# Unrolling every engine's tile loop, with 79 and 39 routed tiles instead of 80 and 40

## The edit

The bound on the routed tiles is no longer rounded so that the number of tiles is even: layer 0 has 79 routed tiles (95 with the shared expert's) and layer 1 has 39. All turns of all stages that use `skewed` are written as straight code on every engine. PE reads the experts' numbers two at a time, in the turn in which a tile with an even number enters. In the attention stage of layer 0 the copy of the folded values B0 to a buffer of their own (vals, by POOL, once for four tiles), which gave the matmul an address that does not depend on the loop's register, goes, and the matmul reads B0 itself.

```diff
-        bound = (B * T * top + experts * (P - 1)) // P
-        self.tiles = bound + (bound + dense * NT) % 2
+        self.tiles = (B * T * top + experts * (P - 1)) // P
...
-def skewed(eng, n, depth, unroll, turn, pause_at=None, pause=None, begin=None):
-    def items(q, s):
-        return [(q * unroll + (s - d), (s - d) % unroll, q + (s - d) // unroll) for d in range(depth + 1)]
-
-    def some(j):
-        return [x if 0 <= x[0] < n else None for x in items(0, j)]
-    peeled = max(depth + 2, unroll)
-    peeled += (n - peeled) % unroll
-    cut = peeled if pause_at is None else peeled + max(pause_at - peeled, 0) // unroll * unroll
-    for j in range(peeled):
-        if j == pause_at:
-            pause()
-        turn(some(j))
-
-    def loop(start, stop):
-        if stop > start:
-            with eng.Fori(0, (stop - start) // unroll) as i:
-                if begin:
-                    begin(i * unroll + start)
-                for u in range(unroll):
-                    turn(items(i, start + u), *((u,) if begin else ()))
-    loop(peeled, cut)
-    if pause_at is not None and pause_at >= peeled:
-        pause()
-    loop(cut, n)
-    for j in range(n, n + depth):
-        turn(some(j))
+def skewed(n, depth, turn, pause_at=None, pause=None):
+    def item(t):
+        return (t, t, t // TPB) if 0 <= t < n else None
+    for j in range(n + depth):
+        if j == pause_at:
+            pause()
+        turn([item(j - d) for d in range(depth + 1)])
...
-                        if r == 0:
-                            pool.wait_ge(s_o, t)
-                            nc.gpsimd.tensor_copy(vals[:, :, :], g.B0[:, b, :, :]).then_inc(s_vals, 1)
...
-                            last = nc.tensor.matmul(y_ps[rows, c * P:(c + 1) * P], vals[:, a, :],
+                            last = nc.tensor.matmul(y_ps[rows, c * P:(c + 1) * P], g.B0[:, b, a, :],
                                                     eT[:, r % 2, a, :], start=False, stop=True, skip_group_check=True)
...
-                def fetch(first):
-                    for k, e in enumerate(experts(first - DEPTH, U + DEPTH - 1)):
-                        loaded[k - DEPTH] = e
-
-                def expert(item, u, lag):
-                    return experts(item[0], 1)[0] if u is None else loaded[u - lag]
-
-                def turn(items, u=None):
+                def turn(items):
                     enter, mid, hidden, leave = items
-                    e_mid = expert(mid, u, 1) if mid else None
-                    e_leave = expert(leave, u, DEPTH) if leave else None
+                    e_mid = loaded[mid[0]] if mid else None
+                    e_leave = loaded[leave[0]] if leave else None
+                    if enter and enter[0] % 2 == 0:
+                        pair = range(enter[0], min(enter[0] + 2, N))
+                        loaded.update(zip(pair, experts(enter[0], len(pair))))
```

More of the change, by code:

```diff
@@ L946, in stage_tiles0 @@
         eT = sb("eT", [P, 2, PAIRS, P])
-        vals = sb("vals", [P, PAIRS, 2 * D0])
         y = sb("y", [P, 2, C])
@@ L954, in stage_tiles0 @@
         l_ps = x_ps[:, C:C + E]
-        s_bq, s_vals = sem("bq"), sem("vals")
+        s_bq = sem("bq")
         s_q, s_qe, s_sc, s_mx, s_sub, s_ex, s_den, s_rd, s_nrm, s_tr, s_ev, s_o, s_y, s_ye, s_wp, s_bias, s_x = (sem(n) for n in (
@@ L960, in stage_tiles0 @@
         s_xn, s_xt, s_xe, s_lg, s_lo = (sem(n) for n in ("xn", "x_transposed", "xT", "logits", "logits_out"))
-        D, U = 4, TPB
+        D = 4
         with nc.Block() as block:
@@ L969, in turn @@
                     sp.dma_start(g.rows[MOE0.name][bass.ds(first_row, P), :], xn[:, r % 2, :]).then_inc(s_stored[r % 2], 16)
-                skewed(sp, NT, 0, 2, turn)
+                skewed(NT, 0, turn)
                 for k in range(2):
@@ L996, in turn @@
                         softmax_scale(nc, ex, rden, s_nrm, r % 2)
-                skewed(pool, NT, D, U, turn)
+                skewed(NT, D, turn)
             @block.tensor
@@ L1062, in turn @@
                         pe.wait_ge(s_ev, 2 * t + 2)
-                        pe.wait_ge(s_vals, b + 1)
                         for a in range(PAIRS):
@@ L1066, in turn @@
                             rows = slice(2 * D0 * q, 2 * D0 * (q + 1))
-                            last = nc.tensor.matmul(y_ps[rows, c * P:(c + 1) * P], vals[:, a, :],
+                            last = nc.tensor.matmul(y_ps[rows, c * P:(c + 1) * P], g.B0[:, b, a, :],
                                                     eT[:, r % 2, a, :], start=False, stop=True, skip_group_check=True)
                         last.then_inc(s_o, 1)
-                skewed(pe, NT, D, U, turn)
+                skewed(NT, D, turn)
             @block.scalar
@@ L1117, in turn @@
                             .then_inc(s_ye, 1)
-                skewed(act, NT, D, U, turn)
+                skewed(NT, D, turn)
             @block.vector
@@ L1152, in turn @@
                         softmax_sum(nc, dve, ex, den, rden, s_den, s_rd, t, r % 2)
-                skewed(dve, NT, D, U, turn)
+                skewed(NT, D, turn)
 def stage_tiles1(nc, g, wr, weights):
@@ L1185, in stage_tiles1 @@
         s_got, s_dense = [sem(f"got{k}") for k in range(R)], [sem(f"dense{k}") for k in range(R)]
-        D, U = 5, TPB
+        D = 5
         with nc.Block() as block:
@@ L1205, in turn @@
                         sp.dma_start(g.sums[bass.ds(first_row, P), :], norm.x[:, r % 2, :]).then_inc(s_kept[r % 2], 16)
-                skewed(sp, NT, D, U, turn)
+                skewed(NT, D, turn)
                 for k in range(2):
@@ L1729, in stage_experts @@
 def stage_experts(nc, g, m, weights, loads_of_weights, gate_first, out=None):
-    I, R, U = m.inter, 4, 8
+    I, R = m.inter, 4
     DEPTH = 3
@@ L1835, in _ @@
                 if not add_up:
-                    skewed(sp, N, LAG, U, turn, first, routed)
+                    skewed(N, LAG, turn, first, routed)
                 for k in range(R):
-                    sp.wait_ge(s_out[k], 16 * (N // R))
+                    sp.wait_ge(s_out[k], 16 * len(range(k, N, R)))
                 if add_up:
@@ L1912, in turn @@
                         last.then_inc(s_ht, 1)
-                skewed(pe, N, DEPTH, U, turn, first, routed, begin=fetch)
+                skewed(N, DEPTH, turn, first, routed)
             @block.scalar
@@ L1946, in turn @@
                             nc.scalar.activation(yg[:, r % R, :], y_ps[r % 2][:, :C], ACT.Copy).then_inc(s_ye, 1)
-                skewed(act, N, DEPTH, U, turn)
+                skewed(N, DEPTH, turn)
             @block.vector
@@ L1978, in turn @@
                             .then_inc(s_hid, 1)
-                skewed(dve, N, DEPTH, U, turn)
+                skewed(N, DEPTH, turn)
 def build(nc, d, out):
```

## What the kernel has to compute

```python
x = x + L0_xattn(layernorm(x), ctx_512)     # 4 x 512 tokens of 256 numbers, f32
x = x + L0_ffn(layernorm(x))                # 16 experts, 4 for each token, inner width 128, and one shared expert
x = x + L1_xattn(layernorm(x), ctx_512)     # 16 heads of 64
x = x + L1_ffn(layernorm(x))                # 8 experts, 2 for each token, inner width 512

# L0_ffn, for the chosen experts e of a token:
#   y = sum_e weight_e * (silu(x @ gate_e.T) * (x @ up_e.T)) @ down_e.T
#   and the shared expert's output is added
# L1_ffn: h = x @ W1_e.T; val, gate = halves of h; out = sum_e weight_e * (val * silu(gate)) @ W2_e.T
```

## The kernel as it stood

| | before |
|---|---|
| time, median of 3 runs (lowest to highest) | 1204.43 us (1202.48 to 1204.67) |
| time of the profiled execution, and its span | 1203.95 us, 1202.2 us |
| mean granted clock of PE, share of full speed | 0.913 |
| busy, share of the span: PE, DVE, ACT, POOL | 80%, 48%, 36%, 45% |
| PE busy from 546 to 724 us (routed tiles of layer 0) | 167.43 of 178 us, granted clock 1.00 |
| PE busy from 945 to 1180 us (tiles of layer 1) | 232.55 of 235 us, granted clock 0.98 |
| transfers of instructions, two queues | 56 packets, 0.69 MB |

### Profiler output for the unedited kernel

One profiled execution on the slowest core, in us unless ns is written; L12 is line 12 of the kernel. 1 busy time (PEld: TensorE's weight loads), 2 busy tenths in 40 slices (PEclk: granted clock), 3 DMA queues, 4 the chain that ended last, 5 costly groups with the idle time before them and its releaser, 6 DMA issues. The chain is left out here.

```text
span 1202.2 us, 17021 instructions
## 1 busy us (share of the span) xinstructions
PE 957.6 (80%) x4852; PEld 607.8 (51%) x4853; DVE 576.7 (48%) x1409; ACT 431.1 (36%) x980; POOL 544.3 (45%) x703
## 2 busy tenths in 40 slices
PE   2465887879579987769999993898983599999994
PEld 1222433334247765547666661566662266666662
DVE  5344545555367757742222223999975322222221
ACT  2114555546235446635444451222220222222221
POOL 0414445433244540235864435666621556655652
PEclk9758999999899987859999997999997699999998
DMA  4326233330100004014444444433315222322233
GB/s 158 99 73 217 52 81 81 80 100 10 39 5 23 18 18 152 19 31 134 130 131 131 131 122 153 130 113 96 95 40 225 97 41 45 48 48 47 45 40 92
DMA packets 61224, 101.84 MB, mean 85 GB/s; under 512 B 12176, under 2 KB 50000, under 8 KB 60496
## 3 DMA queue, kind: packets, MB, share of 16 engines
q1 hardware_dynamic: 45152, 71.23, 18.4%
q0 software_dynamic: 15872, 29.54, 12.2%
q10 hardware_dynamic: 144, 0.38, 0.1%
HBM read 70.44 MB, written 32.57 MB: 86 GB/s over the span
## 5 line engine op out<-in xcount | busy, mean ns | idle before, releaser
L1962 DVE COPY el_hT<-el_h 128x128 f32<-128x128 f32 (+1 forms) x136 | 55.7, 409 | 310.5 <-PE el_h L1910 310.5
L1781 POOL DMA_INDIRECT el_xg<-rows_l,FROM x120 | 115.8, 965 | 101.7 <-PE el_x L1892 83.7
L1879 PE MATMUL el_gu<-gate_up_sb_l,el_xT 128*128 x320 | 146.9, 602 | 1.8 <-ACT el_xT L1934 1.8
L1928 ACT ACTIVATE el_sil<-el_gu 128x128 f32<-128x128 f32 (+1 forms) x136 | 50.5, 371 | 229.6 <-PE el_gu L1879 229.6
L580 ACT ACTIVATE sa_pT<-sa_ps_unit 128x512 f32<-128x512 f32 (+1 forms) x176 | 92.0, 559 | 109.7 <-PE sa_ps_unit L463 109.4
L1879 PE MATMUL el_gu<-shared_weights,el_xT 128*128 x384 | 110.9, 412 | 11.0 <-issue 7.3
L331 POOL TENSOR_SCALAR_AFFINE_SELECT sa_pT<-sa_pT 128x256 f32<-128x256 f32 (+1 forms) x96 | 45.5, 482 | 133.9 <-ACT sa_pT L580 133.9
L638 DVE CUSTOM_DVE_ANT_0 sa_masked<-sa_ps_s,sa_mask 128x384 bf16<-128x384 f32 (+1 forms) x128 | 75.0, 620 | 40.1 <-PE sa_ps_s L448 40.0
L463 PE MATMUL sa_ps_unit<-sa_stack 99*128 99x512 bf16 (+3 forms) x256 | 64.8, 310 | 36.8 <-DMA sa_stack<-sa_mrow 36.6
L1879 PEld LDWEIGHTS el_gu<-shared_weights,el_xT 128*128 128x128 f32 x384 | 66.5, 193 | 49.1 <-issue 43.7
L1879 PEld LDWEIGHTS el_gu<-gate_up_sb_l,el_xT 128*128 128x128 f32 x320 | 58.6, 193 | 61.7 <-issue 61.7
(11 more groups left out here) (239 smaller groups left out, 1894.4 us busy)
## 6 DMA issues: line engine op xcount, KB each, us to landing
sorted_y_l<-el_yg SPq DMA_DIRECT2D x96, 128.0 KB, 2.5
split_keys<-sa_parts SPq DMA_DIRECT2D x16, 384.0 KB, 2.5
sa_stack<-split_keys SPq DMA_DIRECT2D x32, 192.0 KB
shared_weights<-gate_up_l SPq DMA_DIRECT2D x1, 4352.0 KB, 14.1
sa_stack<-split_keys SPq DMA_DIRECT2D x32, 128.0 KB
rows_l<-x_xn SPq DMA_DIRECT2D x32, 128.0 KB, 1.7
shared_weights<-down_l SPq DMA_DIRECT2D x8, 512.0 KB, 3.7
down_sb_l<-down_l SPq DMA_DIRECT2D x1, 2176.0 KB, 8.7
```

The lines of the kernel that those rows point to most:

```text
L1781: nc.gpsimd.indirect_dma_start(xg[:, t % R, :], None, g.rows[m.name], bass.IndirectOffsetOnAxis(ap=g.FROM[:, t - first:t - first + 1], axi ...
L1879: last = nc.tensor.matmul(gu_ps[r % 2][:, n:n + w], xT[:, r % 2, c, :], gate_up[:, e_mid, c, n:n + w], start=c == 0, stop=c == CC - 1)
L1962: nc.vector.tensor_copy(hT[:, r % 2, :, :].rearrange("p c n -> p (c n)"), h_ps[:, :I]).then_inc(s_he, 1)
```

## On the chip

Faster: a run takes 1.6% less time than it did.

| | before | after |
|---|---|---|
| time, median of 4 runs each (lowest to highest) | 1204.07 us (1202.48 to 1204.67) | 1186.88 us (1177.85 to 1187.88) |
| ratio after to before, 95% interval | | 0.9844 (0.9814 to 0.9875) |
| time of the profiled execution, and its span | 1203.95 us, 1202.2 us | 1186.70 us, 1184.9 us |
| mean granted clock of TensorE | 0.913 | 0.909 |
| transfers of instructions | 56 packets, 0.69 MB | 79 packets, 0.99 MB |

Three of the four runs of after lie within 1.2 us of each other, and the fourth is 9 us faster; its granted clock was 0.919 against 0.903 to 0.909 in the others. The two traces compared here are 17.3 us apart.

A forecast was written before the change was run, and what follows sets the result against it. TensorE was taken to bound both expert stages; 7.7 us for tiles, 7.3 us for loop heads and 1.5 us for small things sum to 16.5 us, from 1204.4 to about 1188 us, between 1183 and 1196 us.

The forecast's parts named there:

- A tile of each layer: Both expert stages: one tile fewer on TensorE saves 5.8 us in layer 1 and 1.9 us in layer 0, together 7.7 us.
- The heads of the loops in layer 0: Routed tiles of layer 0: TensorE stood eleven times with nothing to wait for; removing this saves 7.3 us.
- The sequencer jumps back and reads ten experts' numbers: TensorE's loop heads in layer 0: named as what happens at the gap every eight tiles, 2.54 us instead of 1.90.
- No gap in layer 1: Experts of layer 1: matmuls of a tile last three times as long and hide the loop head; nothing counted.
- The new reads stay hidden: TensorE's reads of two numbers every other tile: should add no time, as straight turns with two reads also took 1.9 us.
- The strongest counter-case: Tiles of both layers: fetching long code stalls TensorE or GpSimd, 44 us, time 1232 us; chance of slower by over 0.2% 0.06.
- Small things: Loops of two attention stages, GpSimd's copy of the values, 79 instead of 80 routing columns: estimated to save 1.5 us.

## Review

### Why the prediction was right, and where its sizes were off

**The time.** Forecast were 1188 us, between 1183 and 1196 us, from 7.7 us for two tiles, 7.3 us for the loop heads of layer 0 and 1.5 us for small things. Measured were 1186.88 us against 1204.07 us, ratio 0.9844 (0.9814 to 0.9875). The main cause is that TensorE, which sets the pace of both expert stages, has one tile less to work through in each of them and no longer stands idle at the loop heads of layer 0: from the first to the last gate and up product layer 0 went from 193.2 to 183.0 us and layer 1 from 230.5 to 224.9 us, 15.8 of the 17.3 us between the two traces.

**A tile of each layer, 1.9 and 5.8 us.** This held. With the tile counts alone, loops kept, the kernel took 1194.84 us against 1204.20 us; the stage of layer 0 was 2.5 us shorter (one tile and one loop head) and that of layer 1 5.9 us. The straight code alone, with 80 and 40 tiles, took 1189.16 us, so the medians of the two halves add up to more than the whole change gave; the intervals of the ratios allow for that.

**The heads of the loops in layer 0, 7.3 us.** The mechanism was right, and the size a little low. The gap of 0.54 to 0.79 us at ten heads, and of 0.16 us at the first, is gone in the straight kernel. But the stage got 10.2 us shorter, 8.3 us beside the tile. From start to start, the eleven turns with a head and the eleven behind them took 7.9 us more than the same turns in straight code. Of this, 0.9 us lies in the turns behind the heads, which take 1.98 us and not 1.90. The timeline of TensorE in the kernel before shows where:

```profile
577.55 0.27 PE L1910 MATMUL el_h<-consts,el_hid 128*128 128x128 f32 x1
577.92 1.13 PE L1879 MATMUL el_gu<-shared_weights,el_xT 128*128 x4
```

The products start 0.10 us after the end of the work before them, and 0.02 us after it in other turns; the list of waits doesn't show so short an idle time. The forecast had counted only the gaps of that list. The last 0.3 us lie in the first turns of the shared expert's tiles, where four products took 2.07 us at the lower level of TensorE's clock, against 1.12 us later: one of these turns took 3.56 us before and 3.28 us after. With the straight code alone it took 3.91 us, so that is scatter.

**"The sequencer jumps back and reads ten experts' numbers".** The prediction named both without a split, and the runs showed that most of the cost arises only where they stand in a row. The straight kernel that still reads ten numbers every eighth turn has 0.7 us of idle time in the list there and takes 1186.67 us; the looped kernel that reads them one by one has 1.8 us and takes 1199.56 us; with both it is 7.3 us. Measured from start to start, and so with the idle times too short for the list, it is 1.4, 2.9 and 7.9 us. At the heads that were followed, the sequencer ran 1.3 to 1.4 us ahead of TensorE. The jump with its register work takes 0.6 us of this lead and the read of ten 1.24 to 1.47 us; the jump fits, the read of ten nearly fits, and the two in a row don't. At two of the eleven heads there was no jump back. At the first the loop is only entered, with the read of ten but no counter or branch ahead of it, and the gap was 0.16 us; at the second one loop ends and the next begins, with a branch of 82 ns instead of 208 to 213, and it was 0.54 us. So, by these rows, the jump back itself is only a small part of what the head adds to the read; most of it is counter and register work.

**No gap in layer 1.** The forecast counted nothing there, and this held: the read of ten took 1.07 us, a turn 5.82 us, and with the straight code alone the stage took 230.6 us, as before (230.5 us).

**The new reads stay hidden.** This held: a read of two numbers took 0.53 us on the sequencer, inside its 1.3 us of lead, and in the routed tiles of layer 0 TensorE had no idle time that nothing explained. The strongest counter-case, that fetching the long code stalls TensorE or GpSimd, didn't happen: transfers of instructions grew from 56 packets to 79 (28 to 42 of 16 KB in one queue, 28 to 37 of 8 KB in the other), and TensorE got no new gap in either expert stage. For GpSimd the case could hardly arise: its part of the expert stages was straight code before too. The Trainium skill, page "Runtime: NRT & Kernel Launch", section "Instruction fetch mechanics", says that a long kernel is streamed in 16 KiB blocks at a mostly hidden cost, and that a taken branch forces a fetch before execution goes on where its target lies outside the two pages at hand. The 16 KB packets of the one queue and the missing gaps agree with the first part. For the second, the heads of the loop in layer 0 show a compare and branch of 208 to 213 ns and no longer stall between it and the read; whether their targets lay outside those pages, no row shows.

**Small things, 1.5 us.** This term, for the loops of the two attention stages, a copy on GpSimd and a narrower routing, was mis-sized. Between the two expert stages alone 4.4 us were gained, and elsewhere 3.0 us were lost. In the second cross attention the loop cost something in every turn, not at its head: from one score maximum to the next DVE took 9.87 to 9.90 us in eight looped turns and 9.55 us in straight ones, 2.6 us over the stage. DVE sets the pace there: from 800 to 850 us of the kernel before it was busy for 45.80 us. Its four multiply-and-adds of the gathered rows each wait for the one before, and in the loop the sequencer computes an address ahead of each. The timeline of DVE in the kernel before (start, duration, work) shows the four:

```profile
819.85 1.74 DVE L1345 SCALAR_TENSOR_TENSOR X<-x_got,WK,X 128x256 f32 x3
821.74 0.48 DVE L1345 SCALAR_TENSOR_TENSOR x_cnorm_x<-x_got,WK,X 128x256 f32<-128x256 f32 x1
```

Its sequencer has these instructions for them (ns, then first and last start):

```profile
L1345 DVEq FUSED_REGOPS  x4: 57/57/105, 818.7 to 821.6; - x4
```

In the kernel after, the timeline of DVE has the same four, without the register instructions:

```profile
810.38 1.52 DVE L1319 SCALAR_TENSOR_TENSOR X<-x_got,WK,X 128x256 f32<-128x256 f32 x3
811.94 0.48 DVE L1319 SCALAR_TENSOR_TENSOR x_cnorm_x<-x_got,WK,X 128x256 f32<-128x256 f32 x1
```

From the first to the last start it is 1.89 us before and 1.56 us after, the 0.33 us by which a turn differs. The instructions' own durations are the same. The other two kernels of straight code also took 9.55 us a turn, and the other two looped ones 9.88 us; that the register instructions are the cause is argued from these rows; no run changed them alone. In the first cross attention, from the first to the last score maximum, only 0.7 us was gained (103.5 to 102.8 us).

Another 1.4 of the 4.4 us came from the clock of TensorE, and no run shows that the change raised it. At the end of the second cross attention the 16 products of one tile took 5.06 us in the kernel before (from 898.07 us) and 3.62 us in the kernel after (from 886.73 us); the granted clock over them was 0.70 and 1.00. In the straight kernel that reads ten numbers at a head the same products took 6.29 us, and there the part between the expert stages took 226.8 us, no less than the 226.5 us before the change.

Against that stand losses which the prediction didn't have. The first 323 us, in code that the change doesn't touch, took 1.8 us more, and the end 1.2 us more. For the first part the timeline of TensorE shows where most of it arises. Kernel before:

```profile
29.16 2.40 PE L416 MATMUL sa_ps_pa<-XT,sa_wqk 128*128 128x512 f32 x4 [3.41 <-DVE sa_wqk L654]
```

Kernel after, the same four products:

```profile
29.66 3.78 PE L415 MATMUL sa_ps_pa<-XT,sa_wqk 128*128 128x512 f32 x4 [3.47 <-DVE sa_wqk L653]
```

The same work took 1.38 us longer, after nearly equal idle times (3.41 and 3.47 us). The granted clock was 0.61 from 29 to 36 us before and 0.50 from 29.5 to 36 us after; single products of this kind took 592 ns at the upper and about 1,060 ns at the lower level of TensorE's clock. All three kernels of straight code took 3.78 us here, and the three looped ones 2.40, 3.25 and 3.55 us. Why the clock fell sooner is open. At the end, the first of the last transfers into the sums took 5.09 us instead of 3.86 us; the other two straight kernels had 3.57 and 3.70 us for that transfer, so it is scatter. So the total came out as near as 1.1 us partly by luck: a small term that was 2.9 us too low, half of that by a different clock, met 3.0 us of losses that weren't counted.

### What to carry to other kernels

A loop head costs an engine only what its sequencer needs beyond its lead over the engine: add the jump, the register work and the reads into registers that stand in a row, and compare the sum with the lead (start of the jump in the sequencer's rows to the end of the work that the engine still has). Here the next products also started 0.15 us after the last read had ended, so the loss was the sum less the lead plus these 0.15 us. Where the sum is too long, look at its parts one by one: here dropping the jump alone cut 7.9 us to 1.4 us, and spreading the reads inside the loop cut it to 2.9 us. A loop that reads its numbers in pairs was not tried. On an engine that is busy all the time with short, dependent instructions, compare the distance from start to start in looped and in straight turns too: here it differed by 0.33 us in every turn where the loop computed addresses in registers, and a list of waits hardly shows that. And a bound that is rounded up for the code's sake costs a whole tile's turn on the engine that sets the pace.

### What was not expected of the hardware

- A read of expert numbers from SBUF into TensorE's registers took 0.30 to 0.31 us for one in most cases (up to 0.72 us), 0.53 us for two and 1.24 to 1.48 us for ten in the busy stage of layer 0, and 1.07 to 1.09 us for ten in layer 1. By these rows each further number adds about 0.1 us, or 0.2 us from one to two. The Trainium skill, page "DMA: Bandwidth & Descriptors", section "Latency and other measured facts", gives a floor of about 600 ns for a tensor_load; most single reads here took half that, and the measurement decides.
- TensorE's compare and branch at a loop head took 208 to 223 ns where it jumped back; the shortest, 76 ns, stands at the end of a loop. The Trainium skill, page "Advanced Engine Details and Errata", section "Control Flow Timing", gives about 108 ns; on ScalarE it was 40 to 50 ns here and on VectorE 50 to 80 ns, so it differs by engine.
- The same kernel varied by up to 10 us between runs (1177.85 to 1187.88 us after the change, 1199.69 to 1205.47 us before it). With a mean granted clock of 0.919 against 0.903 to 0.909, the fastest run had more of the clock; in which stretch no trace shows, as that run left none.
